# The first column chunk of the second row block's square, computed within the load

## The edit

The chunk (1, 0) leaves the order behind the load. Its 16 steps of three matmuls go into the load: two steps behind each row block from block 9 on, the last two behind the load, in bank 4, which the Gram chunks no longer use; these, and the transposes of row block 0, rotate through banks 5 to 7. The transposing transfer of row block 1 is issued after the load of block 5 instead of block 9. The spreads and the weight transposes that stood within or behind (1, 0) stand one chunk later in the order.

```diff
--- before.py
+++ after.py
@@ -380,7 +380,7 @@
                     low_done(sp, b - NS)
                     sp.wait_ge(gram_used, NC * (b - NS + 1))
                 sp.dma_start(load[b % NS], adj[b * P:(b + 1) * P, :]).then_inc(adj_loaded[b % NS], 16)
-                if b == 9:
+                if b == 5:
                     turn(1)
             low_done(sp, NB - 1)
             sp.wait_ge(gram_used, NC * NB)
@@ -752,12 +752,12 @@
                     for g in range(4):
                         dve.wait_ge(r_turned, g + 1)
                         v.tensor_copy(RT[:, 0, g // 2, g % 2 * 8:g % 2 * 8 + 8, :].rearrange("p k i -> p (k i)"),
-                                      bank16[4 + g % 2]).then_inc(turned_copied, 1)
+                                      bank16[5 + g % 2]).then_inc(turned_copied, 1)
                 dve.wait_ge(adj_loaded[b % NS], 16 * (b // NS + 1))
                 for c in range(NC):
                     g = NC * b + c
                     dve.wait_ge(gram_ready, g + 1)
-                    v.tensor_tensor_reduce(gram_out[g % 4], load[b % NS][:, c * CW:(c + 1) * CW], bank[4 + g % 4][:, :],
+                    v.tensor_tensor_reduce(gram_out[g % 4], load[b % NS][:, c * CW:(c + 1) * CW], bank[5 + g % 3][:, :],
                                            1.0, 0.0, ALU.mult, ALU.add, outer4[:, b, c:c + 1]).then_inc(gram_used, 1)
             low(NB - 1)
             ch.settle()
@@ -1219,7 +1219,7 @@
                 if g >= 2:
                     pe.wait_ge(turned_copied, g - 1)
                 for k in range(8):
-                    ins = nc.tensor.transpose(bank16[4 + g % 2][:, k * P:(k + 1) * P],
+                    ins = nc.tensor.transpose(bank16[5 + g % 2][:, k * P:(k + 1) * P],
                                               part[:, g // 4, (8 * half + k) * P:(8 * half + k + 1) * P], ident[:, :])
                 ins.then_inc(r_turned, 1)
 
@@ -1267,11 +1267,24 @@
                     if k == NB - 1:
                         ins.then_inc(square_ready, 1)
 
+            def second_row_step(k):
+
+                if k == 0:
+                    turned(pe, 1)
+                hi, lo = RT[:, 1, 0, k, :], RT[:, 1, 1, k, :]
+                mm(bank[4][:, :], hi, Rhi[:, k, 0:CW], start=(k == 0), stop=False)
+                mm(bank[4][:, :], hi, Rlo[:, k, 0:CW], start=False, stop=False)
+                ins = mm(bank[4][:, :], lo, Rhi[:, k, 0:CW], start=False, stop=(k == NB - 1))
+                if k == NB - 1:
+                    ins.then_inc(square_ready, 1)
+
             SQUARE_LAG = 2
+            SECOND_ROW = 9
+            second_row_done = 0
             for g in range(NC * NB):
                 b, c = g // NC, g % NC
-                if g >= 4:
-                    pe.wait_ge(gram_used, g - 3)
+                if g >= 3:
+                    pe.wait_ge(gram_used, g - 2)
                 if g == 2 * NC:
 
                     pe.wait_ge(gram_used, 2 * NC)
@@ -1280,15 +1293,19 @@
                         turn_quarter(quarter)
                     pe.wait_ge(turned_copied, 4)
                 bs, cs = slice(b * P, (b + 1) * P), slice(c * CW, (c + 1) * CW)
-                mm(bank[4 + g % 4][:, :], xT[:, 0, bs], xT[:, 1, cs], start=True, stop=False)
-                mm(bank[4 + g % 4][:, :], xT[0:D, 0, bs], xT_low[:, cs], start=False, stop=True).then_inc(gram_ready, 1)
+                mm(bank[5 + g % 3][:, :], xT[:, 0, bs], xT[:, 1, cs], start=True, stop=False)
+                mm(bank[5 + g % 3][:, :], xT[0:D, 0, bs], xT_low[:, cs], start=False, stop=True).then_inc(gram_ready, 1)
                 if c == NC - 1 and b >= SQUARE_LAG:
                     low_done(pe, b - SQUARE_LAG)
                     square_step(0, b - SQUARE_LAG, range(NC))
+                    while b >= SECOND_ROW and second_row_done <= min(b - SQUARE_LAG, 2 * (b - SECOND_ROW) + 1):
+                        second_row_step(second_row_done)
+                        second_row_done += 1
             pe.wait_ge(gram_used, NC * NB)
             for k in range(NB - SQUARE_LAG, NB):
                 low_done(pe, k)
                 square_step(0, k, range(NC))
+                second_row_step(k)
             low_done(pe, NB - 1)
             pe.wait_ge(gram_used, NC * NB)
 
@@ -1323,16 +1340,16 @@
             for m in range(1, 8):
                 for c in range(NC):
                     for g in range(NC):
-                        if 16 * m + NC * c + g >= FIRST_SLOT:
+                        if 16 * m + NC * c + g >= FIRST_SLOT or (m, c) == (1, 0):
                             continue
                         at = (m, c, g)
-                        if at in ((1, 0, 1), (3, 1, 2), (5, 2, 0)):
+                        if at in ((1, 1, 1), (3, 1, 2), (5, 2, 0)):
                             for q in range(2):
                                 spread(NC * (1, 3, 5).index(m) + q)
-                        if at in ((1, 0, 2), (3, 1, 3), (5, 2, 1)):
+                        if at in ((1, 1, 2), (3, 1, 3), (5, 2, 1)):
                             for q in range(2, NC):
                                 spread(NC * (1, 3, 5).index(m) + q)
-                        if at == (1, 1, 0):
+                        if at == (1, 2, 0):
                             turn_weights()
                         if m == 2 and c == 0:
                             turn_x1(g)
```

## The computation

```
x = layernorm(x + L0(x, adj))        # 1 - 0.1 x - 0.01 sum(x * (adj @ x)): the Gram sum
x = layernorm(x + L1(x, adj))        # uses the square of the normalized adjacency:
    S = laplacian(adj)               # d^-1/2 A d^-1/2
    S = I + t0 * S + t1 * S @ S      # theta has two entries; t = sigmoid(theta)
    S = laplacian(S)                 # needs the row sums of the new S
    S = S * (rank of S in its row < 4)
    x = (S @ x) @ W.T + b
x = layernorm(x + L2(x, adj))        # hyperbolic distances of all pairs, gated by adj
x = layernorm(x + L3(x, adj))        # MLP, and adj @ (x B^T) - rowsum(adj) * (x B^T)
# x is 2048 x 64, adj 2048 x 2048, float32
```

## Baseline

| | |
|---|---|
| time, median of 3 runs (lowest to highest) | 1117.16 us (1116.88 to 1120.1) |
| profiled execution: time, span | 1117.96 us, 1115.9 us |
| PE busy (TensorE) | 993.4 us, 89% |
| DVE busy (VectorE) | 809.5 us, 73% |
| ACT busy (ScalarE) | 426.3 us, 38% |
| chain that ended last | PE 68%, DVE 20%, issue 5%, ACT 3% |

### Profiler output for the unedited kernel

One profiled execution on the slowest core, in us unless ns is written; L12 is line 12 of the kernel. 1 busy time (PEld: TensorE's weight loads), 2 busy tenths in 40 slices (PEclk: granted clock), 3 DMA queues, 4 the chain that ended last, 5 costly groups with the idle time before them and its releaser, 6 DMA issues.

```text
span 1115.9 us, 14264 instructions
## 1 busy us (share of the span) xinstructions
PE 993.4 (89%) x5306; PEld 482.0 (43%) x5306; DVE 809.5 (73%) x1761; ACT 426.3 (38%) x643; POOL 197.0 (18%) x173
## 2 busy tenths in 40 slices
PE   6999999999999996899999999998999987585096
PEld 3333445444444433444444454443454443243076
DVE  5787999699986887675675654577675776766935
ACT  5674300110010013556554551365464645573130
POOL 2352000000022411113121211131130403121000
PEclk9999999999999998999999999999999998555578
DMA  6483623402224405021130304040220100005900
GB/s 215 148 229 147 193 38 98 129 16 61 76 62 123 107 27 118 1 57 62 28 91 16 103 1 118 5 114 1 38 81 1 44 1 5 1 1 212 390 1 21
DMA packets 88196, 88.70 MB, mean 79 GB/s; under 512 B 76672, under 2 KB 76864, under 8 KB 81984
## 3 DMA queue, kind: packets, MB, share of 16 engines
q1 hardware_dynamic: 86080, 85.70, 26.1%
q0 software_dynamic: 2048, 2.10, 0.8%
HBM read 53.71 MB, written 18.35 MB: 65 GB/s over the span
## 4 chain that ended last, share of the span: by engine, by line
PE 68%; DVE 20%; issue 5%; ACT 3%; DMA 1%; POOL 1%; DVEq 0%; SPq 0%; ACTq 0%; POOLq 0%
PE psum L1235 15%; PE psum L1237 15%; PE psum L1236 15%; PE psum L1431 2%; DVE vals L853 2%; PE psum L1434 2%; PE psum L1284 2%; PE psum L1283 2%; DVE idx L860 2%; DVE sm L681 2%; PE psum L1264 1%; PE psum L1266 1%; PE psum L1265 1%; DVE arena L789 1%; PE psum L1497 1%
## 5 line engine op out<-in xcount | busy, mean ns | idle before, releaser
L1235 PE MATMUL psum<-Rhi,arena 128*128 128x512 f16 x960 | 367.2, 383 | 2.4 <-DVE arena L783 2.4
L1236 PE MATMUL psum<-Rlo,arena 128*128 128x512 f16 x960 | 366.5, 382 | 0.0
L1237 PE MATMUL psum<-Rhi,arena 128*128 128x512 f16 x960 | 366.2, 381 | 0.0
L1235 PEld LDWEIGHTS psum<-Rhi,arena 128*128 128x128 f16 x960 | 94.6, 99 | 118.8 <-issue 16.0
L1237 PEld LDWEIGHTS psum<-Rhi,arena 128*128 128x128 f16 x960 | 94.5, 98 | 115.2 <-issue 3.3
L1236 PEld LDWEIGHTS psum<-Rlo,arena 128*128 128x128 f16 x960 | 94.6, 99 | 111.3 <-issue 12.2
L462 POOL DMA_INDIRECT arena<-xw_scratch,idx x64 | 63.8, 996 | 308.1 <-DVE idx L860 250.7
L471 POOL TENSOR_TENSOR arena<-arena 128x512 f32<-128x512 f32 (+3 forms) x40 | 45.1, 1129 | 230.8 <-ACT arena L600 230.7
L467 POOL TENSOR_TENSOR arena<-arena 128x512 f32<-128x512 f32 (+3 forms) x40 | 46.6, 1164 | 220.7 <-DVE arena L1023 220.7
L494 ACT ACTIVATE sm<-sm 128x1 f32<-128x1 f32 (+4 forms) x26 | 5.3, 205 | 187.6 <-DVEq L664 187.5
L825 DVE CUSTOM_DVE_ANT_0 xaug<-Rhi,arena 128x2048 bf16<-128x2048 f16 x32 | 73.2, 2289 | 4.9 <-ACT arena L501 4.0
(11 more groups left out here) (263 smaller groups left out, 1587.2 us busy)
## 6 DMA issues: line engine op xcount, KB each, us to landing
arena<-in_adj_dram SPq DMA_DIRECT2D x32, 1024.0 KB, 6.5
rt_scratch<-arena SPq DMA_DIRECT2D x16, 1024.0 KB, 8.6
Rhi<-rt_scratch SPq DMA_DIRECT2D x16, 512.0 KB, 14.4
Rlo<-rt_scratch SPq DMA_DIRECT2D x16, 512.0 KB, 14.6
arena<-xw_scratch,idx POOLq DMA_INDIRECT x64, 2.9
arena<-in_x_dram SPq DMA_DIRECT2D x1, 512.0 KB, 4.2
xb_scratch<-arena SPq DMA_DIRECT2D x1, 512.0 KB, 3.9
xw_scratch<-arena SPq DMA_DIRECT2D x1, 512.0 KB, 7.9
```

The costliest lines, as they stand in the source:

```text
L1235: mm(o[:, :], hi, Rhi[:, k, cs], start=(k == 0), stop=False)
L1236: mm(o[:, :], hi, Rlo[:, k, cs], start=False, stop=False)
L1237: ins = mm(o[:, :], lo, Rhi[:, k, cs], start=False, stop=(k == NB - 1))
```

## Timing with the edit

The kernel now needs 1.2% more time.

The changed kernel is slower: 1129.92 us, median of 4 runs (1126.46 to 1133.47), against 1117.02 us for the kernel before in the same runs. The ratio is 1.0121, with a 95% interval of 1.0087 to 1.0156, which is 9.7 to 17.4 us. The ratios are those of fast runs and need not be the quotient of two medians.

What follows compares the result with a forecast made beforehand. The prediction took TensorE to bound the kernel where the change acts. It summed 1117.2 + 10.4 = 1127.6 us, plus 0 to 3 us for the clock, and predicted 1128 us, 8 times in 10 between 1123.5 and 1132.

Steps and rivals of the forecast that it cites:

- No hole in the load: Late in the load: TensorE is busy 41.00 of 41.00 us, so the 48 moved matmuls cost 10.4 us wherever they stand.
- Three Gram banks and the earlier transfer cost next to nothing: In the load: three Gram banks instead of four cost almost nothing, as VectorE takes chunks about as fast as TensorE makes them.
- The first spread at 123.2 us: Behind the load: the first spread of the row factors starts near 112.79 + 10.4 = 123.2 us, and VectorE's chain slides by 10.4.
- The sum: Whole kernel: 1117.2 us before plus 10.4 us of delay gives 1127.6 us, with 0 to 3 us more possible.
- A wait of 10.4 us at chunk (1, 2): At chunk (1, 2): TensorE arrives as early as before and stands about 10.4 us for the first fold's bank, instead of 0.02.
- 0 to 3 us for the clock: After TensorE's idle stretch: its granted clock may fall for a moment, by estimate adding 0 to 3 us.
- Nothing gives it back: After chunk (1, 2): the next spreads stand later too, both engines stay 10.4 us late, and no later wait returns it.
- strongest counter: At later waits, at the node terms: VectorE's slack absorbs the delay, time near 1117 us; chance of within 0.3% was 0.07.

## Looking back

### Why the prediction was right, and where a step missed

**The main cause.** The change costs 12 us because TensorE, in the middle of its work, now waits 10.49 us for a PSUM bank that VectorE frees late, and then runs seven matmuls at half its clock, 1.47 us more. The moved chunk fills no hole: it lengthens the load by its own 10.35 us, everything placed behind it in TensorE's order starts that much later, and this includes the four spreads (short matmuls that hand VectorE its row factors), from which VectorE's chain to the first fold hangs (a fold takes a finished chunk of the square out of its bank). Chunk (1, 2), the third column chunk of the second row block, needs that bank. TensorE itself reaches (1, 2) as early as before: at 132.06 us with a load 2.67 us ahead, against 134.71 us. Shown by runs: with the spreads alone put forward the wait fell to 4.98 us and the time to 1123.59 us; with the first four folds alone put forward the wait vanished and the time was 1120.77 us; the same folds in the kernel before gave nothing (1117.19 us).

**No hole in the load: right.** The forecast said that TensorE was full late in the load, the stretch in which the adjacency arrives, and that the 48 moved matmuls cost the same 10.4 us wherever they stand. TensorE is busy 41.00 of 41.00 us between 61 and 102 us in both kernels. The Trainium skill, Perfetto Trace Analysis, section Optimization Strategy, says that where the most-contended engine changes from one regime to the next, interleaving the regimes may help; here it is TensorE on both sides of the border, by those 41.00 us and by the chain of the kernel before, which from 110 to 135 us is TensorE but for 0.02 us; mixing the two gave nothing.

**Three Gram banks and the earlier transfer cost next to nothing: right.** Within the load TensorE's chunks of the Gram product of x now take turns in three banks, and the transfer that transposes the second row block starts earlier. With both kept and chunk (1, 0) put back behind the load, the kernel took 1115.3 us, ratio 1.0003 (0.9973 to 1.0033). The fourth bank is missed early in the load: the changed kernel's TensorE waits 0.70 us for a Gram bank, and then 0.83 us instead of 1.50 us before the transposes behind it.

**The first spread at 123.2 us: missed in the profiled execution.** It came at 120.63 us in the chain of work, from whose 112.79 us the forecast had counted (120.47 and 112.62 us in the timeline). It slid by 7.85 us and not by 10.4. The rest is the load before the moved work: the first Gram chunk of row block 3 (counted from 0) starts at 35.17 us instead of 37.84, 2.67 us sooner, since the Gram matmuls of row block 2 already ran 0.32 us apart in that execution, and 0.54 us apart in the profiled execution of the kernel before. 7.85 + 2.67 = 10.52 us, against 10.35 for the 48 moved matmuls, so the step is right for the moved work. The sum took the two loads to be alike up to that work; they are not, from run to run.

**A wait of 10.4 us at chunk (1, 2): right.** The forecast let VectorE slide by the moved work and TensorE not, so that they meet that much later; the wait is 10.49 us, against 0.02 us before. It does not depend on the length of the load, since both ends of it hang on the same load.

**0 to 3 us for the clock: right in size.** The forecast gave this range without a row behind it; the measured 1.47 us lie in its middle. The granted clock fell to 0.50 while TensorE stood and was 0.50 from 142.5 to 145.5 us, with matmuls 0.43 us apart; before and after they are 0.22 us apart at 1.00. With the spreads put forward, the wait of 4.98 us was followed by matmuls at 0.50 as well; with the folds put forward, the clock stayed at 1.00 through a wait of 2.94 us.

**Nothing gives it back: right for this order of work, but the slack is there.** The forecast named as its strongest counter that VectorE's slack up to its next wait for a spread would absorb the delay. That wait, on VectorE, in the kernel before, in the changed kernel, and in the changed kernel with the first four folds put forward:

```profile
219.29 1.73 DVE L704 TENSOR_SCALAR arena<-identf,sm 128x128 f32<-128x128 f32 x8 [7.69 <-PE psum L1214]
228.58 1.74 DVE L704 TENSOR_SCALAR arena<-identf,sm 128x128 f32<-128x128 f32 x8 [9.14 <-PE psum L1214]
219.93 1.73 DVE L704 TENSOR_SCALAR arena<-identf,sm 128x128 f32<-128x128 f32 x8 [0.44 <-PE psum L1217]
```

In the changed kernel these 7.69 us are of no use, for TensorE, which makes that spread, is late itself: VectorE's wait even grows to 9.14 us. With the folds put forward TensorE stays on time at chunk (1, 2), VectorE catches up inside that wait, which falls to 0.44 us, and 8.7 of the 11.8 us come back. What remains stands earlier, at the transposes of x1, an input that VectorE makes ready. In the kernel before:

```profile
146.71 1.23 DVE L809 TENSOR_TENSOR arena<-arena,sm 128x1024 f32<-128x1024 f32 x1
155.44 0.60 PE L1311 MATMUL psum<-identf,arena 128*64 128x128 f32 x4
```

There x1 is ready at 147.94 us, 7.5 us before TensorE uses it. VectorE's slide of 10.35 us exceeds this by 2.85 us, and with the folds put forward TensorE waits 2.94 us for x1.

**The sum.** 10.49 + 1.47 = 12.0 us, against 12.9 us between the medians and an interval of 9.7 to 17.4 us. The spans of the two profiled executions differ by 10.7 us: 11.8 us lost from the first spread to the wait that both kernels have near 400 us, less 2.5 us by which the changed kernel's load came out ahead, and 1.4 us more behind that wait. The cause of these 1.4 us stays open; the same stretch took 716.8 to 718.9 us in the six executions, 717.3 in the kernel before and 718.7 in the changed one.

### What to carry to other kernels

Before work is moved forward into a stretch, look whether the engine has idle time there; on a full engine it only pushes back what stands behind it in program order, and what hangs on that on other engines. Follow the moved work's neighbours rather than the work: the cost came out at a bank that the moved chunk never uses. When an engine's order is changed, the short instructions that start another engine's long chain (here the four spreads, 3.8 us in two pairs) should go first, and the results that free a buffer should be taken out first; either of them alone gave about half of the loss or more back.

### What the runs showed of the hardware that was not expected

The load of one and the same program is not equally long from run to run, because TensorE's early matmuls run at the higher clock for more or less of the time. Up to this point the kernel before and the one with only its folds put forward have the same instructions. A Gram chunk of two matmuls takes 1.08 us at the lower pace and 0.64 us at the higher. The timeline of TensorE, kernel before:

```profile
14.82 0.61 PE L1283 MATMUL psum<-arena 128*128 128x512 f16 x1 [0.78 <-DVE xaug L728]
15.36 0.60 PE L1284 MATMUL psum<-xaug,arena 64*128 64x512 f16 x1
15.90 0.61 PE L1283 MATMUL psum<-arena 128*128 128x512 f16 x1
...
36.34 0.59 PE L1264 MATMUL psum<-Rhi,arena 128*128 128x512 f16 x1
36.76 0.38 PE L1265 MATMUL psum<-Rlo,arena 128*128 128x512 f16 x1
```

and the kernel before with the folds put forward:

```profile
14.55 0.39 PE L1286 MATMUL psum<-arena 128*128 128x512 f16 x1 [0.78 <-DVE xaug L728]
14.88 0.39 PE L1287 MATMUL psum<-xaug,arena 64*128 64x512 f16 x1
15.19 0.61 PE L1286 MATMUL psum<-arena 128*128 128x512 f16 x1
...
35.20 0.61 PE L1269 MATMUL psum<-Rhi,arena 128*128 128x512 f16 x1
35.63 0.40 PE L1267 MATMUL psum<-Rhi,arena 128*128 128x512 f16 x1
```

The second starts its Grams at the higher pace, falls after one chunk and rises again 1.1 us sooner; its first spread comes at 111.73 us instead of 112.62. Its granted clock is 0.50 (1.2 GHz) from 15.2 to 22.8 us, with TensorE busy all that time, and again from 28.8 to 35.2 us; from 35.7 us on it is 1.00 (2.4 GHz). For the kernel before the profile puts the granted clock at 1.00 in the whole stretch, although its Grams stand 1.08 us apart like those at 0.50: that its clock was low there is read from these distances; its clock column does not show it. The Trainium skill, TensorE: Matmul & The Clock Gate, Part 1 (The HAM clock gate), says that the number of slow matmuls at the start of the same kernel varies from run to run. The two traces above agree.

In the changed kernel the matmuls were at the higher pace from 30.00 us, the third block's Grams, on. In the one with three banks and the early transfer alone, whose load does the same work as that of the kernel before, the first seven Gram chunks already ran 0.64 us apart, and its first spread came at 107.09 instead of 112.62 us. These 5.5 us are about half of the spread of the runs (the kernel before: 1111.5 to 1122.27 us); that the clock makes all of that spread was not shown. From the first spread to the end the three kernels without the moved chunk take 1003.3, 1004.1 and 1002.7 us, while their spans go from 1109.8 to 1115.9 us. So single profiled executions compare better from a common instruction behind the load than by their spans.
